# Causal mask by GpSimd after the exponential, values product two steps behind, in two of three attention segments

**Profiler page.** How to read it: one execution, slowest core, us unless ns; L and a number is a source line. 1 busy time by engine, 2 the same in 40 slices (tenths; PEclk the granted TensorE clock), 3 DMA queues, 4 the chain that set the end, 5 groups by cost and what they waited for, 6 DMA issues and landing times. The chain is left out here.

```text
span 2104.2 us, 33609 instructions
## 1 busy us (share of the span) xinstructions
PE 1786.3 (85%) x12612; PEld 1001.2 (48%) x12612; DVE 1439.8 (68%) x3033; ACT 1047.0 (50%) x1826; POOL 159.0 (8%) x137
## 2 busy tenths in 40 slices
PE   7677998879998978997786799987999897898777
PEld 5533436634433753436462343653444375344646
DVE  5857845578884558838775884558888465883876
ACT  5332674426667432565353266442666743366534
POOL 0310000000000000014131000000000000001413
PEclk9877999979999997998987799997999999799888
DMA  7027201221000136000012710122110014500010
GB/s 220 15 67 119 31 2 43 51 85 38 25 13 2 43 84 99 2 2 1 6 45 72 119 15 2 43 65 78 34 33 3 2 43 100 83 2 2 1 28 24
DMA packets 52000, 91.62 MB, mean 44 GB/s; under 512 B 10484, under 2 KB 43940, under 8 KB 48004
## 3 DMA queue, kind: packets, MB, share of 16 engines
q1 hardware_dynamic: 51832, 89.42, 18.5%
HBM read 65.04 MB, written 23.56 MB: 42 GB/s over the span
## 5 line engine op out<-in xcount | busy, mean ns | idle before, releaser
L1471 DVE TENSOR_REDUCE mx<-ps 128x1 f32<-128x512 f32 (+4 forms) x1248 | 733.1, 644 | 114.4 <-PE ps L1241 84.6
L1449 ACT ACTIVATE probs<-ps 128x1024 f32<-128x1024 f32 (+3 forms) x768 | 583.5, 812 | 288.2 <-PE ps L1268 201.2
L1235 PE MATMUL ps<-arena_k,arena_q 61*128 61x512 bf16 (+7 forms) x1536 | 438.6, 357 | 60.8 <-DMA arena_k<-parts_scratch 26.8
L1262 PE MATMUL ps<-arena_q,arena_k 99*128 99x512 bf16 (+7 forms) x1536 | 363.1, 332 | 24.7 <-ACT probs L1449 10.2
L1295 PE MATMUL ps<-probs,v_aug 128*9 128x512 f32 (+7 forms) x3072 | 320.8, 490 | 0.7 <-ACT u_sb L1437 0.7
L1235 PEld LDWEIGHTS ps<-arena_k,arena_q 96*128 96x128 bf16 (+1 forms) x1536 | 129.3, 101 | 372.1 <-DVE mx L1471 257.0
L1241 PE MATMUL ps<-masks 64*128 64x128 bf16 (+5 forms) x1120 | 193.9, 243 | 0.0
L1262 PEld LDWEIGHTS ps<-arena_q,arena_k 99*128 99x128 bf16 (+1 forms) x1536 | 125.6, 96 | 138.8 <-ACT probs L1449 63.5
L1268 PE MATMUL ps<-masks 128*128 128x128 bf16 (+2 forms) x1536 | 191.5, 211 | 0.0
L673 ACT ACTIVATE sd<-var 128x1 f32<-128x1 f32 x144 | 29.2, 203 | 230.1 <-DVE var L626 230.1
L1268 PEld LDWEIGHTS ps<-masks 64*128 64x128 bf16 (+1 forms) x1536 | 115.8, 96 | 18.0 <-issue 1.2
(11 more groups left out here) (181 smaller groups left out, 2888.8 us busy)
## 6 DMA issues: line engine op xcount, KB each, us to landing
parts_scratch<-attn_tok SPq DMA_DIRECT2D x36, 384.0 KB, 2.9
arena_q<-parts_scratch SPq DMA_DIRECT2D x96, 128.0 KB, 7.6
wL_lo<-wlo_scratch SPq DMA_DIRECT2D x4, 2144.0 KB, 7.9
arena_k<-parts_scratch SPq DMA_DIRECT2D x16, 384.0 KB, 6.9
parts_scratch<-un SPq DMA_DIRECT2D x12, 384.0 KB, 3.9
arena_k<-parts_scratch SPq DMA_DIRECT2D x16, 256.0 KB, 8.8
wA<-in_wA SPq DMA_DIRECT2D x3, 1024.0 KB, 7.5
arena_q<-parts_scratch SPq DMA_DIRECT2D x32, 96.0 KB
```

What stands on the lines that cost most here:

```text
L1235: mm = pe.matmul(bank[:, h, :], aug_q[r0:r0 + rows1, s, slot + h, t * P:(t + 1) * P], aug_k[r0:r0 + rows1, s, slot + h, half * CHUNK:half ...
L1262: return pe.matmul(ps[:, bank + a, 0:N], aug_k[r0:r0 + rows2, s, slot, j * P:(j + 1) * P], aug_q[r0:r0 + rows2, s, slot, q0:q0 + N], start ...
L1449: act.activation(probs[:, i % 4, :, 0:N], ps[:, b:b + 2, 0:N], ACT.Exp, scale=scale).then_inc(exp_done, 1)
L1471: dve.tensor_reduce(mx[:, g % 2, half, t, h0:h0 + per], ps[:, bank, 0:per * n].rearrange("p (h n) -> p h n", h=per), AX, ALU.max).then_inc ...
```

**Starting point.**

| | before |
|---|---|
| time, median of 3 runs | 2102.33 us (2102.27 to 2102.62) |
| profiled execution: its time, its span | 2105.89 us, 2104.2 us |
| mean granted TensorE clock | 0.913 |
| TensorE busy | 1786.3 us (85%) |
| VectorE busy | 1439.8 us (68%) |
| ScalarE busy | 1047.0 us (50%) |
| GpSimd busy | 159.0 us (8%), 137 instructions |
| mask matmuls of the second pass, L1268 (A, B and C) | 1536, 191.5 us busy |

**Task.**

```python
# A: 16 heads of 16, rotary positions; C: 16 heads of 16, biases; B: 32 heads of 8, gated (decay term c)
scores = jnp.einsum('bhqd,bhkd->bhqk', Q, K) / jnp.sqrt(D_KV)
causal = jnp.tril(jnp.ones((s, s), bool))
scores = jnp.where(causal, scores, -jnp.inf)       # C: -10000.0
attn = jax.nn.softmax(scores, axis=-1)
out = jnp.einsum('bhqk,bhkd->bhqd', attn, V)
```

**Patch.** In A and C (`sides == 1`) the mask matmuls of the second pass go. After the exponential of a diagonal step GpSimd sets the masked part of the first 128 columns of each head to zero in place, one instruction for each pair of heads. The values product of a step is issued two steps later in place of one, and `probs` gets a third pair of buffers, in `xnT`. The steps at which the accumulator is kept, turned and normalised move by one with it. B keeps its mask matmuls and its lag of one; the first pass keeps its mask matmuls in all three. Cut to the core (semaphores are now made only where a segment uses them):

```diff
+            extra = xnT[:].rearrange("p k (a n) -> p k a n", a=2)
+            lag = 2 if sides == 1 else 1
+            ring = 2 * (lag + 1)
+            prob = lambda i: probs[:, i % ring] if i % ring < 4 else extra[:, i % ring - 4]
+            cuts = lambda steps: 2 * sum(1 for n in range(steps) if PASS2[n % len(PASS2)][1] >= 4 * PASS2[n % len(PASS2)][0])
...
+                for step in range(groups * len(PASS2)) if sides == 1 else ():
+                    c, j = PASS2[step % len(PASS2)]
+                    if j < 4 * c:
+                        continue
+                    for pair in range(2):
+                        i = 2 * step + pair
+                        pool.wait_ge(exp_done, i + 1)
+                        p = prob(i)[:, :, 0:P]
+                        pool.affine_select(p, p, [[0, 2], [1, P]], ALU.is_ge, 0.0, base=0, channel_multiplier=-1).then_inc(cut, 1)
...
-                    mm = scores(0)
-                    if sides == 1 and j >= 4 * c:
-                        mask(0, 0)
+                    scores(0)
                     mm = scores(1)
-                    if j >= 4 * c:
+                    if sides > 1 and j >= 4 * c:
                         for r in range(sides):
-                            for a in ((1,) if sides == 1 else (0, 1)):
+                            for a in (0, 1):
                                 mm = mask(a, r)
...
                     pe.wait_ge(exp_done, 2 * step + 2)
+                    if sides == 1 and j >= 4 * c:
+                        pe.wait_ge(cut, cuts(step + 1))
...
-                                       probs[:, 2 * (step % 2) + pair, a, 0:N], start=(j == 0), stop=(j == 4 * c + 3))
+                                       prob(2 * step + pair)[:, a, 0:N], start=(j == 0), stop=(j == 4 * c + 3))
...
-                        prev = (g, k - 1) if k else (g - 1, len(PASS2) - 1)
+                        prev = (g, k - lag) if k >= lag else (g - 1, len(PASS2) + k - lag)
...
-                        if k == 5:
+                        if k == lag + 4:
                             turn_out(g, 0)
-                        if k == 1 and g:
+                        if k == lag and g:
                             turn_out(g - 1, 1)
-                values(groups - 1, len(PASS2) - 1)
+                for k in range(len(PASS2) - lag, len(PASS2)):
+                    values(groups - 1, k)
...
-                            if i >= 4 and pair == 0:
-                                act.wait_ge(pv_done, g * len(PASS2) + k - 1)
+                            if i >= ring and pair == 0:
+                                act.wait_ge(pv_done, g * len(PASS2) + k - lag)
...
-                        if k == 4:
+                        if k == lag + 3:
                             keep(g, 0)
-                        if k == 0 and g:
+                        if k == lag - 1 and g:
                             keep(g - 1, 1)
```

More of the change, by code:

```diff
@@ L1036, in attention @@
             sem = lambda s: ph.sem(f"{name}_{s}")
[L1037 to L1043, removed]
+            p_ready, f_ready, cast1, rem1, cast2, rem2, v_ready, v_kept, ones = (
+                sem(s) for s in ("p_ready", "f_ready", "cast1", "rem1", "cast2", "rem2", "v_ready", "v_kept", "ones"))
+            if rope:
+                r_ready, cos_ready, roped, src_ready = (sem(s) for s in ("r_ready", "cos_ready", "rope", "src_ready"))
+            if gates:
+                z_ready, gact, gdve, summed, carried, gate_parts, gstored = (
+                    sem(s) for s in ("z_ready", "gact", "gdve", "summed", "carried", "gate_parts", "gstored"))
+                gates_in = [sem(f"gates_in{s}") for s in range(SLOTS)]
             stored = [sem(f"stored{b}") for b in range(3)]
@@ L1048, in attention @@
                 sem(s) for s in ("filled", "p1_ready", "p1_free", "mp_ready", "turned", "mT_ready"))
+            if sides == 1:
+                cut = sem("cut")
             p2_ready, exp_done, pv_done, u_ready, normed, chain, clean = (
@@ L1262, in scores @@
                         return pe.matmul(ps[:, bank + a, 0:N], aug_k[r0:r0 + rows2, s, slot, j * P:(j + 1) * P],
-                                         aug_q[r0:r0 + rows2, s, slot, q0:q0 + N], start=True, stop=(j < 4 * c))
+                                         aug_q[r0:r0 + rows2, s, slot, q0:q0 + N], start=True, stop=(sides == 1 or j < 4 * c))
                     def mask(a, r):
@@ L1445, in act @@
                             act.wait_ge(p2_ready, i + 1)
-                            if i >= 4 and pair == 0:
-                                act.wait_ge(pv_done, g * len(PASS2) + k - 1)
+                            if i >= ring and pair == 0:
+                                act.wait_ge(pv_done, g * len(PASS2) + k - lag)
                             b = 2 + 2 * (i % 2)
-                            act.activation(probs[:, i % 4, :, 0:N], ps[:, b:b + 2, 0:N], ACT.Exp, scale=scale).then_inc(exp_done, 1)
-                        if k == 4:
+                            act.activation(prob(i)[:, :, 0:N], ps[:, b:b + 2, 0:N], ACT.Exp, scale=scale).then_inc(exp_done, 1)
+                        if k == lag + 3:
                             keep(g, 0)
-                        if k == 0 and g:
+                        if k == lag - 1 and g:
                             keep(g - 1, 1)
```

**After the run.** Faster: a run takes 1.0% less time than it did.

| | before | after |
|---|---|---|
| time, median | 2102.47 us (2102.27 to 2106.01) | 2083.39 us (2082.84 to 2083.91) |
| profiled execution: its time, its span | 2105.89 us, 2104.2 us | 2083.22 us, 2081.6 us |
| mean granted TensorE clock | 0.913 | 0.916 |
| TensorE busy | 1786.3 us | 1755.3 us |
| VectorE busy | 1439.8 us | 1438.2 us |

The ratio is 0.9897 (95% interval 0.9877 to 0.9917): 19.1 us less. The profiled execution of before ran 3.6 us above that kernel's median of three runs, so the spans, 22.6 us apart, overstate the gain.

What follows compares the result with a forecast made beforehand. TensorE was taken to bound the groups of A and C. The terms -19.5 (twelve groups), -4 (four last groups) and +5 (ends) summed to -18.5 us, so about 2084 us, range 2069 to 2102.

Steps and rivals of the forecast that it cites:

- 512 mask matmuls leave TensorE's stream: Diagonal steps of A and C: 512 matmuls of 0.06 us removed, 30.7 us if every gap closes, not all expected back.
- Twelve groups with a first pass beside them: Groups of A and C carrying the next group's first pass: about 85% of their 23 us gained, some 19.5 us.
- Four last groups: Last groups of A and C, no first pass beside them: exponentials close behind TensorE, about 4 us of 7.7 gained.
- A select: GpSimd in the diagonal steps: 0.5 to 0.8 us per select, 1.0 to 1.6 us for a step's two.
- The rival: Diagonal steps: 1.5 us selects delay values products, costing 64 us against 30 saved, some 2136 us; slower by over 0.2%: 0.13.
- The ends: Segment ends in A and C: two selects add about 1.2 us before the accumulator's copy, four times, some 5 us.
- The second step of lag covers the queue on GpSimd: Diagonal steps of A and C: most steps outlast their two selects, and the second step of lag covers the queue.

**Why the prediction came close, and where its terms missed.**

The kernel was forecast at 2084 us and took 2083.39, but two of the terms were off by 2.4 and 2.7 us and nearly cancelled, and within the largest term two effects that the forecast put at nothing, 4.9 and 3.1 us, worked against each other. That the sum came so close is luck.

**Main cause: 512 mask matmuls leave TensorE's stream.** The forecast was that TensorE bounds the attention groups of A and C and each of those matmuls costs 0.06 us there. With the second step of lag in place, but the masks still multiplied in and no GpSimd work, the groups of A and C took 459.5 us in all; with neither mask matmuls nor selects they took 440.3. That is 19.2 us for the matmuls, out of the 30.7 that 512 of 0.06 us make: 15.0 in the twelve groups that carry the next group's first pass, 3.7 in the four last groups, 0.5 at the four ends (from the last exponential to the accumulator's copy).

**Twelve groups with a first pass beside them: 19.5 us forecast, 16.8 measured.** This is the term that was mis-sized, on the high side. It took the removed matmuls to be worth 85% of their 23 us; they were worth 15.0, or 65%. The second step of lag, put at nothing, gained 4.9 by itself (370.1 to 365.2 us with the masks still multiplied in), and the selects, also put at nothing here, took 3.1 back (350.2 us without them, 353.3 with them).

The reason given, that VectorE's row maxima pace TensorE once its stream is shorter, was right, though VectorE's share of a 25 us stretch of A rose from 83% to 86 and not to near 90. With the maxima taken over half the columns in both kernels, the change gains 23.1 us in these groups, the lag's gain included; in the eight of them that ran at a clock of 1.00 in all four kernels it gains 13.4 instead of 9.3. That shows the pacing for the change as a whole; the removed matmuls alone were not timed with the shorter maxima. What was missed is how the selects make VectorE worse: in each of the twelve groups two instructions of its split of the maxima ran beside a select and took 0.39 and 0.27 us instead of 0.19 and 0.18. TensorE waits for that chain, 6.0 us in the twelve groups against 3.2 without the selects.

**Four last groups: 4 us forecast, 3.6 measured.** No first pass stands beside TensorE there; the exponentials of ScalarE do, with two pairs of PSUM banks between them. The weight loads for the scores waited for exponentials for 9.7 us in one such group, against 8.6 before. The selects cost nothing there: the four took 86.4 us with and without them.

**A select: 0.5 to 0.8 us estimated, 0.41 measured.** It was sized by GpSimd's product of two operands, and a select reads one. The rival, a select of 1.5 us that holds up the values products and takes the kernel to 2136 us, needed a duration nearly four times the measured one.

**The ends: 1.2 us each forecast, 0.65 measured.** Two selects were to stand one after the other ahead of the last copy of the accumulator, but the first of them begins before the exponentials end, so only part of the pair shows. With the selects and one step of lag the copy came 1.17 us after the last exponential, instead of 0.53 before the change. The forecast missed that the longer lag delays this copy too: with the lag alone, without a select, it came after 1.02 us, because the last values products follow in one row. The two delays run side by side, and together they make 1.18. This cost, counted as 5 us, was 2.6.

**The second step of lag covers the queue on GpSimd: shown in part.** With the selects kept and the lag put back to one step, the time was 0.9948 of before (0.9928 to 0.9968) instead of 0.9897, and the groups and ends of A and C lost 8.1 of the 17.8 us, some 1.4 of these with a lower clock in two groups. TensorE then stood still ahead of values products for 4.2 us in all, most of it in the last groups and at the ends. The rest of the loss lies in the twelve groups, and there the lag gains as much by itself, which the forecast did not count; how much of it is the cover for GpSimd stays open. Over all groups and ends the lag alone is worth 2.7 us by the trace, 0.9969 of the time (0.9953 to 0.9984).

The terms sum to 16.8 + 3.6 - 2.6 = 17.8 us, and 19.1 were measured. The 1.3 us left lie outside the groups of A and C or in the spread of the runs; which it is stays open.

**What to carry to other kernels.**

Work taken off a full engine is worth its whole stream only until the next engine's pace shows: here the change gained 23.1 us in twelve groups with a lighter VectorE, 16.8 with the real one. A longer lag between stages can be worth something by itself, so time it by itself before it is put down as cover. When idle GpSimd takes work over, look for the end of the stage, where its work and the lag show bare, and look for short VectorE instructions in a chain that another engine waits for: here two of them in each group were what it slowed.

**What the runs showed of the hardware.**

A GpSimd select in SBUF held VectorE up although the two shared no data: a tensor-scalar operation of 32 elements took 0.39 us instead of 0.19, a cast of 32 elements 0.27 instead of 0.18, and both ended 0.04 us after the select beside them. So it was in all twelve groups where they met a select; in the twenty groups where they met none, and in the kernel without selects, they took 0.19 and 0.18. A two-operand instruction of VectorE that began with a select kept its 0.19 us; that select took 0.46 us instead of 0.41. The maxima, which read PSUM, averaged 0.64 us before and after alike.

The Trainium skill, page "Advanced Engine Details and Errata", section "VectorE Performance Modes", says that VectorE's second SBUF port is shared with GpSimd, so that GpSimd instructions and VectorE's two-port ones block each other. The trace agrees for the cast and the tensor-scalar operation, which read and write SBUF with one source and waited 0.09 and 0.20 us; which mode they ran in, no run here shows.
